# Cross-attention with a gate: scores of tiles 5 to 7 moved ahead of the gate tiles

## The diff under test

On TensorE scores(4), scores(5) and scores(6) now come ahead of gate tile 0, and scores(7) ahead of gate tile 1; gate tiles 2 and 3 follow without scores between them. The list `uses` is rewritten to that order. VectorE takes row_max, normalize and square_up of tiles 6 and 7 earlier, and each placed_lo(t) from t = 1 on stands ahead of the gate_arg of the same number instead of behind it. ScalarE takes exponentials(6) and (7) earlier, placed_hi(1) ahead of gate_tanh(1) and placed_hi(2) ahead of mean_square(1), placed_hi(3) ahead of mean_square(2). SP has send(2) and fetch(2) ahead of store(0), send(3) and fetch(3) ahead of next_x(3) and store(1). No instruction is added, removed or resized.

```diff
--- before.py
+++ after.py
@@ -191,8 +191,8 @@
 
         uses = [("scores", 0), ("scores", 1), ("scores", 2), ("turn", 0), ("scores", 3), ("turn", 1),
                 ("turn", 2), ("wc", 0), ("turn", 3)]
-        uses += [("scores", 4), ("scores", 5), ("gate", 0), ("scores", 6), ("gate", 1), ("scores", 7)]
-        uses += [("gate", j) for j in range(2, B * T)]
+        uses += [("scores", 4), ("scores", 5), ("scores", 6), ("gate", 0), ("scores", 7)]
+        uses += [("gate", j) for j in range(1, B * T)]
 
         def banks(kind, j):
             return uses.index((kind, j)) % PAIRS
@@ -282,14 +282,14 @@
             fetch(0)
             send(1)
             fetch(1)
+            send(2)
             next_x(2)
+            fetch(2)
             store(0)
-            send(2)
-            fetch(2)
+            send(3)
+            fetch(3)
             next_x(3)
             store(1)
-            send(3)
-            fetch(3)
             next_x(4)
             store(2)
             for j in range(3, LAST):
@@ -423,19 +423,19 @@
             split_hi(*range(34, NB))
             exponentials(4)
             exponentials(5)
+            exponentials(6)
             gate_tanh(0)
             placed_hi(0)
             mean_square(0)
-            exponentials(6)
+            exponentials(7)
+            placed_hi(1)
             gate_tanh(1)
-            placed_hi(1)
+            placed_hi(2)
             mean_square(1)
-            exponentials(7)
             gate_tanh(2)
+            placed_hi(3)
             mean_square(2)
-            placed_hi(2)
             gate_tanh(3)
-            placed_hi(3)
             mean_square(3)
             for c in range(KE):
                 attended_hi(1, c)
@@ -629,33 +629,33 @@
             normalize(4)
             row_max(5)
             square_up(0)
+            row_max(6)
             normalize(5)
+            square_up(1)
+            normalize(6)
             gate_arg(0)
-            square_up(1)
+            square_up(2)
             gated_context(0)
             fuse(0)
-            row_max(6)
+            row_max(7)
             placed_lo(0)
+            normalize(7)
+            square_up(3)
             finish(0)
-            normalize(6)
+            placed_lo(1)
             gate_arg(1)
-            square_up(2)
             gated_context(1)
             fuse(1)
-            row_max(7)
-            placed_lo(1)
+            placed_lo(2)
             finish(1)
-            normalize(7)
             gate_arg(2)
-            square_up(3)
             gated_context(2)
             fuse(2)
-            placed_lo(2)
+            placed_lo(3)
             finish(2)
             gate_arg(3)
             gated_context(3)
             fuse(3)
-            placed_lo(3)
             finish(3)
             for c in range(KE):
                 attended_lo(1, c)
@@ -836,11 +836,11 @@
             turn(3)
             gate_weights(1)
             attended(0)
+            scores(4)
+            scores(5)
             for t in range(T):
-                if t == 0:
-                    scores(4)
-                if t < T - 1:
-                    scores(5 + t)
+                if t < 2:
+                    scores(6 + t)
                 gate_from_x(t)
                 gate_from_attended(t)
                 context(t)
```

## What the kernel has to compute

```python
memory_proj = einsum('bme,de->bmd', memory, W_mem)            # (2, 1024, 512), e = 256
scores = einsum('bnd,bmd->bnm', x, memory_proj) / sqrt(512)   # (2, 512, 1024)
attn = softmax(scores, axis=-1)
memory_context = einsum('bnm,bmd->bnd', attn, memory_proj)
gate = sigmoid(einsum('bnf,df->bnd', concat([x, memory_context], -1), W_gate) + b_gate)
fused = x + gate * memory_context
return rmsnorm(fused) * norm_w
```

## Baseline

| | |
|---|---|
| median of 3 timed runs | 123.19 us (122.06 to 124.49) |
| the profiled execution, its own time | 121.74 us |
| its span, first to last instruction | 120.0 us |
| TensorE busy | 111.8 us, 93% of the span |
| VectorE, ScalarE, GpSimd busy | 76.6, 55.3, 20.0 us |
| mean granted clock of TensorE | 0.986 of full speed |

### Profiler output for the unedited kernel

One profiled execution on the slowest core, in us unless ns is written; L12 is line 12 of the kernel. 1 busy time (PEld: TensorE's weight loads), 2 busy tenths in 40 slices (PEclk: granted clock), 3 DMA queues, 4 the chain that ended last, 5 costly groups with the idle time before them and its releaser, 6 DMA issues.

```text
span 120.0 us, 1570 instructions
## 1 busy us (share of the span) xinstructions
PE 111.8 (93%) x547; PEld 93.2 (78%) x547; DVE 76.6 (64%) x116; ACT 55.3 (46%) x100; POOL 20.0 (17%) x25
## 2 busy tenths in 40 slices
PE   6799999999999999999999999999699999999910
PEld 6578888888788888888888888888488888889900
DVE  0399979897999500659973898947450022777791
ACT  4598576649887921843206265252400030234511
POOL 2000000000000699690000205010030000011120
PEclk9999999999999999999999999999999999999995
DMA  2999994427955760000454592856812000034222
GB/s 66 328 370 325 292 399 175 146 89 201 303 180 172 216 246 4 0 0 0 175 173 182 146 321 92 258 234 146 261 38 79 5 0 0 0 105 157 87 87 87
DMA packets 11095, 18.45 MB, mean 154 GB/s; under 512 B 1232, under 2 KB 4048, under 8 KB 11088
## 3 DMA queue, kind: packets, MB, share of 16 engines
q1 hardware_dynamic: 10656, 17.70, 45.7%
q10 hardware_dynamic: 432, 0.66, 1.7%
HBM read 14.16 MB, written 4.19 MB: 153 GB/s over the span
## 4 chain that ended last, share of the span: by engine, by line
PE 81%; issue 5%; DVE 4%; DMA 3%; ACT 3%; POOL 1%; POOLq 1%; DVEq 0%; ACTq 0%
PE acc L767 18%; PE wide L716 18%; PE wide L785 16%; PE acc L691 10%; PE wide L813 6%; PE wide L798 6%; PE wide L744 5%; DMA ring<-xT 3%; PE wide L730 3%; ACT squares L394 2%; DVE gate L546 2%; DVE gate L539 2%; POOL rstd L323 1%; POOLq L29 1%; ACT xT_hi L344 1%
## 5 line engine op out<-in xcount | busy, mean ns | idle before, releaser
L323 POOL TENSOR_TENSOR rstd<-mean_sq,neg_half 128x1 f32<-128x1 f32 x8 | 6.4, 797 | 56.4 <-ACT squares L394 53.3
L523 DVE TENSOR_TENSOR wgT_lo<-acc,wgT_hi 128x512 fp32r<-128x512 f32 x4 | 2.6, 686 | 16.8 <-ACT wgT_hi L383 16.8
L716 PE MATMUL wide<-ctxT_hi,qT_hi 128*128 128x512 f32 x32 | 12.6, 392 | 0.0
L716 PE MATMUL wide<-ctxT_hi,qT_lo 128*128 128x512 f32 x32 | 12.5, 390 | 0.0
L716 PE MATMUL wide<-ctxT_lo,qT_hi 128*128 128x512 f32 x32 | 12.5, 389 | 0.0
L358 ACT ACTIVATE probs<-wide,neg_max 128x1024 f32<-128x1024 f32 x8 | 8.9, 1115 | 7.6 <-DVE neg_max L482 7.6
L318 POOL TENSOR_TENSOR wgT_lo<-ring,wgT_hi 128x512 fp32r<-128x512 f32 x4 | 5.4, 1379 | 38.8 <-ACT wgT_hi L344 38.8
L482 DVE TENSOR_REDUCE neg_max<-wide 128x1 f32<-128x1024 f32 x8 | 9.8, 1221 | 2.3 <-PE wide L716 2.1
L387 ACT ACTIVATE gate<-gate 128x512 f32<-128x512 f32 x7 | 4.4, 629 | 12.9 <-DVE gate L533 12.9
L383 ACT ACTIVATE wgT_hi<-acc 128x512 fp32r<-128x512 f32 x4 | 2.2, 596 | 15.3 <-PE acc L767 15.3
L785 PE MATMUL wide<-wgT_lo,xT_hi 128*128 128x512 f32 (+1 forms) x36 | 8.8, 365 | 0.0
(11 more groups left out here) (91 smaller groups left out, 248.4 us busy)
## 6 DMA issues: line engine op xcount, KB each, us to landing
ring<-ctxT SPq DMA_DIRECT2D x8, 256.0 KB, 4.1
ring<-w_gateT SPq DMA_DIRECT2D x8, 256.0 KB, 5.2
ring<-ctxN SPq DMA_DIRECT2D x8, 256.0 KB, 5.1
xr<-x_rows SPq DMA_DIRECT2D x8, 256.0 KB, 3.3
passage<-ring SPq DMA_DIRECT2D x4, 512.0 KB, 3.1
ring<-passage SPq DMA_DIRECT2D x16, 128.0 KB, 2.8
out<-res SPq DMA_DIRECT2D x7, 256.0 KB, 2.0
ring<-xT SPq DMA_DIRECT2D x6, 256.0 KB, 5.6
```

Of the source, the lines that this page charges most:

```text
L323: nc.gpsimd.tensor_tensor(rstd[:, col], mean_sq[:, col], neg_half[:], ALU.pow)\
L716: last = nc.tensor.matmul(wide[:, banks("scores", j), h], qT_s[left][:, c, rows], ctxT_s[right][:, c, cols], start=(c == 0 and (left, righ ...
```

## On the chip

The edit saved 0.95% of the run time.

The changed kernel takes 120.91 us in the median of 13 runs (120.51 to 122.79); the kernel before, run beside it, 122.33 us (121.10 to 124.49). The ratio is 0.9905, with a 95% interval of 0.9878 to 0.9932: 1% faster, clear of zero and inside 2%. Executions of both kernels fall into two groups some 1.5 us apart, and the ratios here compare the faster group of each. The profiled execution took 120.74 us, its span is 119.0 us (120.0 before).

A forecast was written before the change was run, and what follows sets the result against it. TensorE was taken to bound the kernel. Removing the 1.09 us hole at attended(1) and its 0.10 us slow start saves 1.2 us, off the 123.19 median: 122.0 us, range 120.7 to 123.6.

The forecast's parts named there:

- The hole and its releaser: TensorE, in front of attended(1) (L767): a 1.09 us hole, released by ScalarE's placed_hi(3), which waited for the fetch from DRAM.
- So the hole comes from a list order: the probabilities of tile 7 set out too late.: SP: send(3) goes at 77.54 because square_up(3) stands behind gate_arg(2) on VectorE; this makes the hole at attended(1).
- in place of next_x(2) and store(0), which moved the same 512 KB: SP: send(2) goes at once after fetch(1)'s issue, at 67.86, replacing a load and a store of 256 KB each.
- as now: Tile 1's fetch, fetch(1), lands at 70.73, the same time as in the kernel before.
- L + 5.6: VectorE: gated_context(2) ends 5.6 us after tile 2 lands at L, so 80.7 to 82.6, wanted at 82.90.
- The covers: TensorE: time to spare ahead of gate_from_x(5), 0.3 to 2.2 us, and ahead of attended(1), 0.7 to 4.1 us.
- No change: Rival, chance 0.07: TensorE's own issue before L767 causes the hole, which stays; 123.2 us.
- The slower one: Rival, chance 0.05: placed_lo(2) at the head of VectorE's list blocks gate_arg(2) while the fetch is late; 125.7 us.
- its point: The point of no gain: tile 2 landing at 78.5, gated_context(2) ending 1.2 us after 82.90.
- A smaller gain: Rival, chance 0.16: gated_context(2) or placed_hi(3) comes a little late; 122.6 with half the gain left, up to 123.2 us.
- A larger one: Rival, chance 0.12: send(3) and fetch(3) take 16% longer in the timed runs, so 2.5 us could go; 120.7 us.

The follow-up runs named there:

- the first experiment: The kernel before with gate_from_x(6) put ahead of attended(1) on TensorE, no other list touched: ratio 1.007 to the kernel before.
- SP's list alone: The kernel before with only SP's list of the changed kernel: 120.95 us, ratio 0.9891; again with more rounds 121.05 us, ratio 0.9918.
- the added reads: The kernel before with SP's list of the changed kernel, plus three reads of 256 KB into an unused tile: ratio 1.0009 to the kernel before.
- the late fetch: The changed kernel with a 256 KB read that SP waits for ahead of fetch(2): 121.8 us, ratio 0.9987 to the kernel before.
- its swap: The late fetch again, with placed_hi(2) moved behind gate_tanh(2) and placed_lo(2) behind fuse(2): 121.54 us, ratio 1.0011 to the kernel before.
- TensorE's order alone: The kernel before with only TensorE's order and the bank list of the changed kernel: ratio 1.0255 to the kernel before.
- the run with two holes 14 us apart: The changed kernel with gate_from_x(6) put ahead of attended(1): 126.59 us, ratio 1.0385 to the kernel before.

## Looking back

### Why the prediction was right, point by point

- **The forecast.** 1.2 us off one execution's own time, 121.74 to 120.5: the profiled execution took 120.74, and 0.17 of the 0.24 between them is its later opening. The ratio forecast, 0.990, is the 0.9905 measured. 122.0 us came from taking the 1.2 off the median of the three runs shown; with more runs that median is 122.33, not 123.19. The base was mis-sized by 0.9 us, the step was not, so 120.91 lies 1.1 us under the forecast, near the lower end of the range; the execution's own time would have been the better base.
- **The hole and its releaser.** Right, and shown by the first experiment: other matmuls in front of L767 remove its hole.
- **"So the hole comes from a list order: the probabilities of tile 7 set out too late."** Only half right. The late start is there, but SP's list alone, with square_up(3) still at 76.05 to 77.28, closes the hole too. The hole was in part the length of tile 7's trip, 8.01 us in the earlier trace rows and 7.54 with SP's list alone, and the added reads bring a hole back; the prediction took that length as given. The changed kernel goes the other way: its trip is longer, 3.69 + 5.37 = 9.06 us, and it wins by starting 3.9 us earlier by TensorE's pace (73.78 less 0.17, for 77.54).
- **"in place of next_x(2) and store(0), which moved the same 512 KB".** fetch(1) came in 0.7 us earlier by TensorE's pace (70.22 less 0.17, against 70.73), where I had written "as now". With the spread of fetch(1) given above, that one profile shows neither that the new neighbours were lighter nor that they were not. No term of the sum hung on it.
- **VectorE, ScalarE and SP, step by step.** square_up(3) at 69.0 came at 69.2; tile 2 at 75.1 to 77.0 came at 75.7; gated_context(2) at L + 5.6 came at L + 5.5; tile 3 at 80.3 to 83.8 came at 82.8; placed_hi(3) at 81.5 to 84.9 ended at 83.9. The covers of 0.3 to 2.2 and 0.7 to 4.1 us were 1.85 and 1.88. Sends took a little longer than the 3.05 to 3.64 taken: 3.70 and 3.69, both beside a load or a store.
- **The rivals.** "No change" is out by the first experiment. The slower one has its mechanism, shown by the late fetch and its swap, and its point lies where I put it: 2.70 us of delay cost 0.9, the cover being 1.85. A smaller gain did not come. A larger one did not come either.
- **What the change's four lists are worth.** Against SP's list alone, the moved scores and the reordered lists of VectorE and ScalarE brought no time that can be measured. They move the end of placed_hi(3) from 0.1 us to 1.9 us ahead of attended(1) (85.91 for 86.01, and 83.91 for 85.79): a reserve, at the price of a shorter one at gate_from_x(5) and of needing SP's list (some six microseconds without it).

### What to carry to other kernels

When an engine that sets the time waits once, follow the wait back through every queue to the transfer, and look at what else is in flight beside it: keeping loads and stores that nobody waits for behind a transfer that somebody does can be worth as much as starting it earlier, as it was here. Before moving a block into a hole, ask what the block covered where it stood. And try the lists of a change one at a time: here one of the four, SP's, brought all that could be measured, while TensorE's order alone, or the changed kernel without SP's list, cost more than the whole change gained.

### What the runs showed of the hardware

A wait of TensorE can cost more than itself. In the run with two holes 14 us apart, of 2.47 and 1.95 us, the granted clock fell to its 1.2 GHz level behind the second (0.57 in 104 to 108) and 1.6 us were lost on top; with the second hole alone, in the first experiment, it stayed at 1.00 (100 to 108). With TensorE's order alone, behind the hole of 2.94 us (columns as in the stretches above):

```profile
70.00:75.00 5.00, 5.00 (x14) 3.84 (x13) 0.40 (x1) 0.00 (x0) 0.00 (x0) 0.50 0.48 141
```

the clock is 0.50 for 70 to 75 us and gate 1 takes 8.49 us (68.84 to 77.33) instead of 5.44. This was the longest of that run's five executions and the only one profiled, so it is not shown that the clock falls there every time. The Trainium skill, TensorE: Matmul & The Clock Gate, section "Part 1: The HAM clock gate (the "warmup" mystery)", names these two levels and says that inactivity throttles the array; the rows agree. The hole of 1.09 us in the kernel before left the clock at 1.00 (84 to 92), so none of the gain came from it.
